# Causal linear attention with feed-forward on one core: score tiles without their upper-right quarter, two heads' keys stacked for the first 64 queries

## The chip, the cores and the metric

The kernel runs on one core of a Trainium2 chip. Its engines work side by side and are ordered by semaphores: TensorE (PE, matmuls; PEld are its weight loads), VectorE (DVE), ScalarE (ACT), GpSimd (POOL) and SyncE (SP, DMA issue). The metric is device time in microseconds (us) of one execution; less is better.

## What is computed

The input x has 16 sequences of 256 tokens with 128 features, all float32. A layer of linear attention and a feed-forward layer follow each other, each with layer norms and a residual. The change touches the attention, which has 16 heads of 8 features and works in chunks of 128 tokens; a sequence is two chunks:

```python
q = phi(proj(Wq, bq)); k = phi(proj(Wk, bk)); v = proj(Wv, bv)   # phi(x) = elu(x) + 1
mask = jnp.tril(jnp.ones((C, C), bool))                           # C = 128
def step(carry, inp):
    S, z = carry
    qi, ki, vi = inp
    scores = jnp.einsum('bqd,bkd->bqk', qi, ki)
    scores = jnp.where(mask, scores, jnp.zeros((), scores.dtype))
    num = jnp.einsum('bqk,bkd->bqd', scores, vi) + jnp.einsum('bqd,bde->bqe', qi, S)
    kcum = jnp.cumsum(ki, axis=1) + z[:, None, :]
    den = jnp.sum(qi * kcum, axis=-1, keepdims=True)
    out = num / den
    ...
```

So a query sees keys up to its own place in the chunk, and of the chunk before it only the sum S. Of a chunk's 128 x 128 scores, the quarter of the last 64 keys with the first 64 queries is masked as a whole.

## The kernel before

The 4096 tokens are 32 tiles of 128, in 8 groups of four tiles (a tile is a chunk). Each engine has one program, written out by hand; its order is fixed, and waits on semaphores tie the engines together. The loop over n from 1 to 6 mixes three groups: feed-forward of group n - 1 and the end of n - 2, attention of n, projections of n + 1. PE's order in the loop is in lines 1150 to 1179; before it stand groups 0 and 1 (lines 1120 to 1148), behind it the last group in two halves (lines 1181 to 1208).

For every tile c of a group there is this path:

- `scores(G, c)`, PE, line 1005: four matmuls, one for each quad g of four heads. The weights are the 32 rows of kT (keys) of the quad for the tile's 128 tokens, the moving side is qm, 32 rows by 512 columns: the queries four times, each time with only one head slot j left nonzero. The four row groups of 32 rows write four banks of `bank_s`, keys in the partitions, four heads x 128 queries in the columns. All 16 heads fill all of `bank_s`, and there is only one, so scores of the next tile wait for the mask of this one (`sm_ready`).
- `mask_scores(G, c)`, DVE, line 699: one multiplication of the four banks by the 0/1 mask `causal`, repeated for 16 heads, into one of two `sm` buffers: 128 partitions x 2048 elements.
- `numerators(G, c)`, PE, line 1027: for each head slot j and each quad g one matmul; weights `vpad`, the tile's 128 tokens by 32 columns, of which the 8 of head slot j hold values and the others zeros; moving side `sm` of that head, 128 columns; it accumulates over j into 32 partitions of `bank_o`. Four column tiles of PE. For the second chunk of a sequence a matmul with the state (line 1022) starts the sum.

`v_out(G)`, ACT, line 509, copies the values of a group from `bank_b` into `vpad` in four copies, one a tile. `accumulate_state` (line 983) reads the values back from `vpad`. The zeros in `vpad` come from two memsets on DVE at the start (lines 816 and 817), the mask from one select on POOL (line 335).

Other places that the prediction names: `transpose_rden` (PE, line 959) waits for `rden_wide` (ACT, line 523). ACT's order in the loop (lines 620 to 644) is normalise_x, xT_out, k_out, normalise_t, q_out, v_out, hT_out (line 549, which waits for PE's transposes of z, line 1052), qm_out, a table load with two silu, squares_u, widen_rden (rden_wide), and the rest. On PE, between the transposes of z and transpose_rden, stand numerators (n, 2), fc1 0 and 1, denominators, scores (n+1, 0) and fc1 2.

Of the kernel before, what the change touches and what calls it, by code (L numbers as in the profile page):

```python
# [7 lines left out]
P = 128  # L8
D = 128
H = 16  # L10
# [5 lines left out]
VT = JH * (P + DH)  # L16
# [9 lines left out]
def build(nc, x, Wq, bq, Wk, bk, Wv, bv, Wo, bo, gamma, beta, q1, s1, b1, q2, s2, b2, out):  # L26
# [9 lines left out]
    with ExitStack() as ctx:  # L36
        def sb(name, shape, dt=F32):
            return ctx.enter_context(nc.sbuf_tensor(name, shape, dt))
# [6 lines left out]
        causal = sb("causal", [P, P])  # L45
# [45 lines left out]
        vpad = [sb(f"vpad{i}", [P, TILES, VT]) for i in range(2)]  # L91
# [8 lines left out]
        sm = [sb(f"sm{i}", [P, H, P]) for i in range(2)]  # L100
# [43 lines left out]
        zeros_ready = sem("zeros_ready")  # L144
        w_in_psum = sem("w_in_psum")
# [131 lines left out]

        def score_bank(i):
            return bank_s[:, 4 * i:4 * i + 4, :].rearrange("p h q -> p (h q)")
# [41 lines left out]
        def _(pool):  # L321
# [13 lines left out]
            nc.gpsimd.affine_select(out=causal[:], in_=causal[:], compare_op=ALU.is_ge, fill=0.0, base=0,  # L335
                                    pattern=[[1, P]], channel_multiplier=-1).then_inc(masks_ready, 1)
            pool.wait_ge(ident_ready, 1)
            nc.gpsimd.tensor_scalar(cmat[:], ident[:], 1.0, -1.0 / P, ALU.mult, ALU.add).then_inc(cmat_ready, 1)

# [126 lines left out]
        def _(act):  # L466
# [32 lines left out]
            def v_out(G):  # L499
                act.wait_ge(v_in_psum, G + 1)  # L500
                if G < 2:
                    act.wait_ge(zeros_ready, 2)
                fourth(act, num_in_psum, G - 2, 3)
                for c in range(TILES):
                    dst = vpad[G % 2][:, c, :].rearrange("p (j r) -> p j r", j=JH)[:, :, 0:P]
                    dst = dst.rearrange("p j (g r) -> p j g r", g=QUADS)[:, :, :, 0:DH]
                    dst = dst.rearrange("p j g e -> p g j e")
                    src = bank_b[:, tile(c)].rearrange("p (g j e) -> p g j e", g=QUADS, j=JH)
                    last = nc.scalar.activation(dst, src, ACT.Copy)
                last.then_inc(v_ready, 1)  # L510
# [76 lines left out]
            use_exp()  # L587
            act.wait_ge(w_in_psum, 1)
# [77 lines left out]
        def _(dve):  # L666
# [25 lines left out]
            def mask_scores(G, c):  # L692
                k = 4 * G + c
                dve.wait_ge(scores_in_psum, k + 1)
                if k == 0:
                    dve.wait_ge(masks_ready, 2)
                if k >= 2:
                    dve.wait_ge(num_in_psum, k - 1)
                nc.vector.tensor_tensor(sm[c % 2][:], bank_s[:], causal[:, None, :].to_broadcast([P, H, P]),  # L699
                                        ALU.mult).then_inc(sm_ready, 1)  # L700
# [201 lines left out]
        def _(pe):  # L902
# [72 lines left out]
            def accumulate_state(G):  # L975
# [4 lines left out]
                for b in range(2):  # L980
                    v_rows = vpad[G % 2][:, 2 * b, :].rearrange("p (j r) -> p j r", j=JH)[:, :, 0:P]
                    v_rows = v_rows.rearrange("p j (g r) -> p j g r", g=QUADS)[:, :, :, 0:DH]
# [4 lines left out]
            def scores(G, c):  # L987
# [15 lines left out]
                for g in range(QUADS):  # L1003
                    rows = slice(32 * g, 32 * g + 32)
                    last = nc.tensor.matmul(bank_s[:, JH * g:JH * (g + 1), :].rearrange("p j q -> p (j q)"),  # L1005
                                            kT[G % 2][rows, tile(c)],
                                            qm[G % 2][rows, c, :, :].rearrange("p j q -> p (j q)"),
                                            start=True, stop=True)
                last.then_inc(scores_in_psum, 1)

            def numerators(G, c):
# [12 lines left out]
                pe.wait_ge(sm_ready, 4 * G + c + 1)  # L1024
                for j in range(JH):
                    for g in range(QUADS):
                        last = nc.tensor.matmul(bank_o[32 * g:32 * g + 32, tile(c)],  # L1027
                                                vpad[G % 2][:, c, j * P + 32 * g:j * P + 32 * g + 32],
                                                sm[c % 2][:, JH * g + j, :],
# [200 lines left out]
```

## Time and profile before

| what | us |
|---|---|
| three runs | 218.66, 219.98 (median), 222.77 |
| the profiled execution | 220.17 |
| its span, first to last instruction | 218.4 |
| PE, DVE, ACT, POOL busy in the span | 200.6, 175.5, 123.8, 113.2 |
| mean granted TensorE clock | 0.981 of full speed |

The span is what the rows below cover; 1.8 us of the execution lie around it. Busy time of PE is modelled, as its matmuls overlap. In the rows, L1005 is line 1005 of the kernel, `a<-b,c` names what is written and what is read, `x8` is a count of instructions, and the last brackets tell how long the engine idled before and what ended that.

### The profile page before, as it was taken

The page shows a single profiled execution, that of the slowest core. Times are in us where ns is not written, and L with a number is a line of the kernel's source. Part 1 is how long each engine was busy: PE and PEld are TensorE (multiplying, and loading weights), DVE is VectorE, ACT ScalarE, POOL GpSimd, SP SyncE. Part 2 cuts the span into 40 slices and gives each one's busy share as a digit, 9 for nine tenths or more (in the row PEclk, how much of TensorE's full clock was granted, in tenths as well). Part 3 has the DMA queues.
Part 4 walks back from the last instruction along what each step waited for, and adds up shares of the span by engine and source line. Part 5 has one row for each costly group of instructions (what it writes and reads, how often), then busy time and mean ns, then how long its engine had stood idle before and what let it go on. Part 6 is the DMA issues. An engine that isn't in the chain of part 4 may idle for free.

```text
span 218.4 us, 5418 instructions
## 1 busy us (share of the span) xinstructions
PE 200.6 (92%) x2040; PEld 135.5 (62%) x2040; DVE 175.5 (80%) x382; ACT 123.8 (57%) x313; POOL 113.2 (52%) x208
## 2 busy tenths in 40 slices
PE   6579998895999999999999999999999999998980
PEld 5454666462568556765676656955676567765970
DVE  6779996899489888989798978978798977977332
ACT  2175495156562786448771896278654881154641
POOL 3220550039323398455874388248845484386853
PEclk9889999998899999999999999999999999999998
DMA  5890000000000000100010001000010001000103
GB/s 144 198 274 10 3 3 3 3 0 0 0 3 2 3 0 3 50 3 2 3 48 3 0 0 53 0 3 0 3 50 5 0 3 48 5 0 3 48 0 96
DMA packets 8063, 5.85 MB, mean 27 GB/s; under 512 B 347, under 2 KB 7014, under 8 KB 8038
## 3 DMA queue, kind: packets, MB, share of 16 engines
q1 hardware_dynamic: 8016, 5.51, 9.0%
q8 instruction: 16, 0.26, 0.5%
q14 instruction: 9, 0.07, 0.1%
q10 hardware_dynamic: 22, 0.01, 0.0%
HBM read 3.41 MB, written 2.10 MB: 25 GB/s over the span
## 4 chain that ended last, share of the span: by engine, by line
PE 73%; DVE 14%; POOL 6%; issue 4%; ACT 2%; POOLq 0%; DVEq 0%; ACTq 0%
PE bank_s L1005 14%; PE bank_o L1027 12%; PE bank_a L1086 9%; PE bank_a L1074 6%; PE bank_b L1074 6%; DVE sm L699 5%; PE bank_a L934 3%; PE bank_c L1043 3%; PE bank_c L923 3%; PE bank_c L952 3%; PE bank_b L940 2%; PE bank_a L983 2%; PE bank_c L1052 2%; DVE t L773 2%; PE bank_b L915 2%
## 5 line engine op out<-in xcount | busy, mean ns | idle before, releaser
L699 DVE TENSOR_TENSOR sm<-bank_s,causal 128x2048 f32<-128x2048 f32 x32 | 73.1, 2284 | 9.2 <-PE bank_s L1005 8.9
L1005 PE MATMUL bank_s<-qm,kT 32*128 32x512 f32 x256 | 36.5, 639 | 2.7 <-DVE sm L699 1.3
L1027 PE MATMUL bank_o<-sm,vpad 128*32 128x128 f32 x1024 | 34.6, 276 | 0.0
L1086 PEld LDWEIGHTS bank_a<-w2c,act_h 128*128 128x128 f32 x224 | 26.1, 191 | 7.9 <-DVE state L745 3.8
L1027 PEld LDWEIGHTS bank_o<-sm,vpad 128*32 128x32 f32 x1024 | 26.0, 109 | 6.0 <-issue 3.3
L1086 PE MATMUL bank_a<-w2c,act_h 128*128 128x128 f32 x224 | 28.6, 281 | 0.8 <-ACT act_h L557 0.8
L400 POOL TENSOR_TENSOR qkcum<-qT,kcum 128x512 f32<-128x512 f32 x8 | 10.3, 1284 | 32.4 <-issue 18.5
L485 ACT ACTIVATE xnT<-bank_b 128x512 f32<-128x512 f32 x7 | 4.2, 597 | 26.5 <-PE bank_b L915 26.5
L387 POOL TENSOR_SCALAR tr<-t,r_t,nb_t 128x128 f32<-128x128 f32 x32 | 17.9, 571 | 0.4 <-POOL nb_t L380 0.2
L557 ACT ACTIVATE act_h<-bank_b,b1c 128x512 f32<-128x512 f32 (+1 forms) x16 | 10.5, 658 | 11.9 <-PE bank_b L1074 11.9
L1074 PE MATMUL bank_b<-hT,w1c 128*128 128x512 f32 (+1 forms) x32 | 17.1, 618 | 0.0
L1074 PE MATMUL bank_a<-hT,w1c 128*128 128x512 f32 x28 | 16.1, 658 | 0.7 <-ACT hT L549 0.7
L543 ACT ACTIVATE z<-t,r_t 128x128 f32<-128x128 f32 x32 | 10.3, 393 | 11.1 <-POOL r_t L367 11.1
L364 POOL TENSOR_SCALAR ve_t<-mv_t 128x4 f32<-128x4 f32 (+1 forms) x9 | 2.1, 233 | 23.6 <-DVE mv_t L673 23.6
L1005 PEld LDWEIGHTS bank_s<-qm,kT 32*128 32x128 f32 x256 | 10.1, 182 | 6.5 <-issue 3.1
L557 ACT ACTIVATE act_h<-bank_a,b1c 128x512 f32<-128x512 f32 x14 | 9.5, 680 | 5.0 <-PE bank_a L1074 5.0
L490 ACT ACTIVATE k_exp<-bank_c,cols 128x512 f32<-128x512 f32 x8 | 5.5, 687 | 11.7 <-PE bank_c L923 11.7
L355 POOL TENSOR_SCALAR ve_a<-mv_a 128x4 f32<-128x4 f32 (+1 forms) x9 | 1.8, 194 | 18.9 <-DVE mv_a L673 18.9
L565 ACT ACTIVATE sq_scrap<-u 128x128 f32<-128x128 f32 x32 | 9.4, 300 | 2.9 <-DVE u L789 2.7
L952 PEld LDWEIGHTS bank_c<-headsel,qkcum 128*128 128x128 f32 x64 | 8.7, 201 | 3.6 <-issue 3.6
L732 DVE TENSOR_SCALAR qm<-qT,jmask 128x512 f32<-128x512 f32 (+1 forms) x21 | 10.9, 571 | 0.0
L393 POOL TENSOR_TENSOR res<-tr,b2h_row 128x512 f32<-128x512 f32 (+1 forms) x9 | 10.3, 1146 | 0.8
(139 smaller groups left out, 416.5 us busy)
## 6 DMA issues: line engine op xcount, KB each, us to landing
y<-o_sb SPq DMA_DIRECT2D x7, 256.0 KB, 2.3
x_all<-L_attn_x SPq DMA_DIRECT2D x3, 256.0 KB, 2.9
q_sb<-L_ffn_fc_q SPq DMA_DIRECT2D x2, 256.0 KB, 4.8
s_row<-L_ffn_fc_scales SPq DMA_DIRECT2D x2, 256.0 KB, 6.7
y<-o_sb SPq DMA_DIRECT2D x2, 128.0 KB, 1.8
w_raw<-L_attn_Wk SPq DMA_DIRECT2D x1, 64.0 KB, 2.6
w_raw<-L_attn_Wq SPq DMA_DIRECT2D x1, 64.0 KB, 2.6
w_raw<-L_attn_Wv SPq DMA_DIRECT2D x1, 64.0 KB, 2.5
```

Source lines behind the costliest of these rows:

```text
L387: last = nc.gpsimd.tensor_scalar(tr[:, late(U), c, :], t[U % 4][:, c, :], r_t[:, 0, c:c + 1], nb_t[:, c:c + 1], ALU.mult, ALU.add)
L393: nc.gpsimd.tensor_tensor(res[:, late(U), part(U), :], tr[:, late(U), part(U), :], b2h_row[:, None, :].to_broadcast([P, size(U), D]), ALU. ...
L400: nc.gpsimd.tensor_tensor(qkcum[:], qT[G % 2][:], kcum[:], ALU.mult).then_inc(qkcum_ready, 1)
L543: last = nc.scalar.activation(z[:, c, :], t[U % 4][:, c, :], ACT.Copy, scale=r_t[:, 1, c:c + 1])
L557: nc.scalar.activation(act_h[:, i, span(U)], fc1_bank(U, i)[:, span(U)], ACT.Silu, bias=b1c[:, i:i + 1]).then_inc(act_ready, 1)
L699: nc.vector.tensor_tensor(sm[c % 2][:], bank_s[:], causal[:, None, :].to_broadcast([P, H, P]), ALU.mult).then_inc(sm_ready, 1)
L732: last = nc.vector.tensor_scalar(qm[G % 2][:, c0:, j, :], qT[G % 2][:].rearrange("p (t q) -> p t q", q=P)[:, c0:, :], jmask[:, j:j + 1], N ...
L952: last = nc.tensor.matmul(bank_c[:, c * H:(c + 1) * H], qkcum[:, tile(c)], headsel[:], start=True, stop=True)
L1005: last = nc.tensor.matmul(bank_s[:, JH * g:JH * (g + 1), :].rearrange("p j q -> p (j q)"), kT[G % 2][rows, tile(c)], qm[G % 2][rows, c, :, ...
L1027: last = nc.tensor.matmul(bank_o[32 * g:32 * g + 32, tile(c)], vpad[G % 2][:, c, j * P + 32 * g:j * P + 32 * g + 32], sm[c % 2][:, JH * g ...
L1074: nc.tensor.matmul(fc1_bank(U, i)[:, span(U)], w1c[:, tile(i)], hT[:, span(U)], start=True, stop=True).then_inc(fc1_in_psum, 1)
L1086: last = nc.tensor.matmul(fc2_bank(U)[:, tile(c)], act_h[:, i, tile(c)], w2c[:, i, :], start=i == 0, stop=i == FB - 1)
```

## The change

Each head's 128 x 128 scores are cut into blocks of 64 queries (HP = 64). The first 64 queries need only the first 64 keys: scores of 64 keys x 64 queries. Two heads' blocks are stacked in the 128 partitions: head slots 0 and 1 in partitions 0 to 63, slots 2 and 3 in 64 to 127. So a quad's bank holds two stacked blocks and four full ones (128 keys x the last 64 queries), six blocks of 64 columns, 384 of 512. The scores are 16 matmuls on tiles of 32 rows x 64 columns: eight of 128 moving columns (two heads), then eight of 256 (four heads, half the keys each). The mask takes in 1536 elements. The numerators are 8 matmuls for the first 64 queries (weights `vtwo`, values of the first 64 tokens of two heads stacked in the same way) and 16 for the last 64, all with 64 moving columns. `v_out` makes three copies: two of 64 partitions into `vtwo`, one of all four tiles into `vpad`, which gets a layout of its own (a head slot every 520 columns). ACT zeroes `vtwo` once at the start, and POOL builds the mask with three selects behind `cmat`.

```diff
-VT = JH * (P + DH)
+HP = P // 2
+BLOCKS = 2 + JH
+STEP = GT + DH
...
-        causal = sb("causal", [P, P])
+        causal = sb("causal", [P, BLOCKS, HP])
...
-        vpad = [sb(f"vpad{i}", [P, TILES, VT]) for i in range(2)]
+        vpad = [sb(f"vpad{i}", [P, JH * STEP]) for i in range(2)]
+        vtwo = sb("vtwo", [P, 2, 2 * STEP + 2 * DH])
...
-        sm = [sb(f"sm{i}", [P, H, P]) for i in range(2)]
+        sm = [sb(f"sm{i}", [P, QUADS, BLOCKS, HP]) for i in range(2)]
...
+        def stagger(rows, j0, n):
+
+            return rows[:, j0 * DH:j0 * DH + n * STEP].rearrange("p (i f) -> p i f", f=STEP)[:, :, 0:GT].rearrange(
+                "p i (t f) -> p i t f", f=JH * DH)[:, :, :, 0:DH]
+
+        def slot(rows, i, c, g):
+            start = i * GT + c * P + g * JH * DH
+            return rows[:, start:start + JH * DH]
...
-            nc.gpsimd.affine_select(out=causal[:], in_=causal[:], compare_op=ALU.is_ge, fill=0.0, base=0,
-                                    pattern=[[1, P]], channel_multiplier=-1).then_inc(masks_ready, 1)
             pool.wait_ge(ident_ready, 1)
             nc.gpsimd.tensor_scalar(cmat[:], ident[:], 1.0, -1.0 / P, ALU.mult, ALU.add).then_inc(cmat_ready, 1)
+            pool.wait_ge(cmat_ready, 1)
+            for k, rows in enumerate((slice(0, HP), slice(HP, P))):
+                pool.wait_ge(masks_ready, 1 + k)
+                nc.gpsimd.affine_select(out=causal[rows, 0:2, :], in_=causal[rows, 0:2, :], compare_op=ALU.is_ge,
+                                        fill=0.0, base=0, pattern=[[0, 2], [1, HP]],
+                                        channel_multiplier=-1).then_inc(masks_ready, 1)
+            pool.wait_ge(masks_ready, 3)
+            nc.gpsimd.affine_select(out=causal[:, 2:BLOCKS, :], in_=causal[:, 2:BLOCKS, :], compare_op=ALU.is_ge,
+                                    fill=0.0, base=HP, pattern=[[0, JH], [1, HP]],
+                                    channel_multiplier=-1).then_inc(masks_ready, 1)
...
-                for c in range(TILES):
-                    dst = vpad[G % 2][:, c, :].rearrange("p (j r) -> p j r", j=JH)[:, :, 0:P]
-                    dst = dst.rearrange("p j (g r) -> p j g r", g=QUADS)[:, :, :, 0:DH]
-                    dst = dst.rearrange("p j g e -> p g j e")
-                    src = bank_b[:, tile(c)].rearrange("p (g j e) -> p g j e", g=QUADS, j=JH)
-                    last = nc.scalar.activation(dst, src, ACT.Copy)
-                last.then_inc(v_ready, 1)
+                if G < 2:
+                    act.wait_ge(vtwo_zeroed, 1)
+                src = bank_b[:].rearrange("p (t j e) -> p j t e", j=JH, e=DH)
+                nc.scalar.activation(stagger(vtwo[0:HP, G % 2, :], 0, 2), src[0:HP, 0:2, :, :], ACT.Copy)
+                nc.scalar.activation(stagger(vtwo[HP:P, G % 2, :], 2, 2), src[0:HP, 2:4, :, :], ACT.Copy)
+                nc.scalar.activation(stagger(vpad[G % 2][:], 0, JH), src, ACT.Copy).then_inc(v_ready, 1)
...
             use_exp()
+            nc.scalar.activation(vtwo[:].rearrange("p b f -> p (b f)"),
+                                 ones[:, 0:1].to_broadcast([P, 4 * STEP + 4 * DH]), ACT.Copy,
+                                 scale=0.0).then_inc(vtwo_zeroed, 1)
...
                 if k == 0:
-                    dve.wait_ge(masks_ready, 2)
+                    dve.wait_ge(masks_ready, 4)
...
-                nc.vector.tensor_tensor(sm[c % 2][:], bank_s[:], causal[:, None, :].to_broadcast([P, H, P]),
-                                        ALU.mult).then_inc(sm_ready, 1)
+                nc.vector.tensor_tensor(sm[c % 2][:].rearrange("p g b q -> p g (b q)"),
+                                        bank_s[:].rearrange("p (g j) q -> p g (j q)", g=QUADS)[:, :, 0:BLOCKS * HP],
+                                        causal[:].rearrange("p b q -> p (b q)")[:, None, :].to_broadcast(
+                                            [P, QUADS, BLOCKS * HP]), ALU.mult).then_inc(sm_ready, 1)
...
-                    v_rows = vpad[G % 2][:, 2 * b, :].rearrange("p (j r) -> p j r", j=JH)[:, :, 0:P]
-                    v_rows = v_rows.rearrange("p j (g r) -> p j g r", g=QUADS)[:, :, :, 0:DH]
+                    v_rows = stagger(vpad[G % 2][:], 0, JH)[:, :, 2 * QUADS * b:2 * QUADS * b + QUADS, :]
...
-                for g in range(QUADS):
-                    rows = slice(32 * g, 32 * g + 32)
-                    last = nc.tensor.matmul(bank_s[:, JH * g:JH * (g + 1), :].rearrange("p j q -> p (j q)"),
-                                            kT[G % 2][rows, tile(c)],
-                                            qm[G % 2][rows, c, :, :].rearrange("p j q -> p (j q)"),
-                                            start=True, stop=True)
+
+                banks = bank_s[:].rearrange("p (g j) q -> p g (j q)", g=QUADS)
+                for h in range(2):
+                    for g in range(QUADS):
+                        rows = slice(32 * g, 32 * g + 32)
+                        nc.tensor.matmul(banks[h * HP:(h + 1) * HP, g, 0:2 * HP], kT[G % 2][rows, c * P:c * P + HP],
+                                         qm[G % 2][rows, c, 2 * h:2 * h + 2, 0:HP], start=True, stop=True,
+                                         tile_position=(32 * g, h * HP))
+                for h in range(2):
+                    for g in range(QUADS):
+                        rows = slice(32 * g, 32 * g + 32)
+                        last = nc.tensor.matmul(banks[h * HP:(h + 1) * HP, g, 2 * HP:BLOCKS * HP],
+                                                kT[G % 2][rows, c * P + h * HP:c * P + (h + 1) * HP],
+                                                qm[G % 2][rows, c, :, HP:P], start=True, stop=True,
+                                                tile_position=(32 * g, h * HP))
                 last.then_inc(scores_in_psum, 1)
...
                 pe.wait_ge(sm_ready, 4 * G + c + 1)
+                for i in range(2):
+                    for g in range(QUADS):
+                        nc.tensor.matmul(bank_o[32 * g:32 * g + 32, c * P:c * P + HP], slot(vtwo[:, G % 2, :], i, c, g),
+                                         sm[c % 2][:, g, i, :], start=i == 0 and not after_state, stop=i == 1,
+                                         skip_group_check=True)
                 for j in range(JH):
                     for g in range(QUADS):
-                        last = nc.tensor.matmul(bank_o[32 * g:32 * g + 32, tile(c)],
-                                                vpad[G % 2][:, c, j * P + 32 * g:j * P + 32 * g + 32],
-                                                sm[c % 2][:, JH * g + j, :],
+                        last = nc.tensor.matmul(bank_o[32 * g:32 * g + 32, c * P + HP:(c + 1) * P],
+                                                slot(vpad[G % 2][:], j, c, g), sm[c % 2][:, g, 2 + j, :],
                                                 start=j == 0 and not after_state, stop=j == JH - 1,
                                                 skip_group_check=True)
                 last.then_inc(num_in_psum, 1)
```

## Rows read from the trace of the kernel before

**Rows 1.** The page, part 1: busy us (share of the span) x instructions.
```profile
PE 200.6 (92%) x2040; PEld 135.5 (62%) x2040; DVE 175.5 (80%) x382; ACT 123.8 (57%) x313; POOL 113.2 (52%) x208
```

**Rows 2.** Windows: stretch, its length, each engine's busy us, PEclk the granted clock.
```profile
30.00:48.00 18.00, 16.36 (x214) 10.34 (x206) 15.57 (x36) 9.09 (x19) 3.71 (x7) 1.00 0.01 2
48.00:63.80 15.80, 13.24 (x124) 8.05 (x116) 11.59 (x20) 9.25 (x20) 9.10 (x15) 0.89 0.00 1
...
87.61:111.41 23.80, 23.80 (x255) 15.81 (x254) 20.61 (x45) 15.63 (x39) 14.42 (x26) 1.00 0.04 13
```

**Rows 3.** The chain that ended last, a steady stretch: start us, us, what.
```profile
98.51 0.89 PE bank_b L940 x8
99.40 1.07 PE bank_s L1005 x8
...
101.06 1.01 PE bank_o L1027 x32
...
103.98 0.80 PE bank_c L952 x8
```

**Rows 4.** Lines 1027 and 1005, all calls: duration ns min/median/max, starts, shape.
```profile
L1027 PEld LDWEIGHTS bank_o<-sm,vpad x1024: 106/110/110, 23.9 to 196.3; 128*32 128x32 f32 x171
L1027 PE MATMUL bank_o<-sm,vpad x1024: 272/273/297, 23.9 to 196.4; 128*32 128x128 f32 x171
...
L1005 PEld LDWEIGHTS bank_s<-qm,kT x256: 181/182/184, 16.6 to 191.4; 32*128 32x128 f32 x128
L1005 PE MATMUL bank_s<-qm,kT x256: 587/625/692, 16.6 to 191.8; 32*128 32x512 f32 x128
```

**Rows 5.** The same view in two windows: line 1027, 77.30:77.42; line 1005, 33.2:33.3.
```profile
L1027 PEld LDWEIGHTS bank_o<-sm,vpad x10: 106/109/110, 77.2 to 77.3; 128*32 128x32 f32 x10
L1027 PE MATMUL bank_o<-sm,vpad x8: 272/285/297, 77.2 to 77.3; 128*32 128x128 f32 x8
...
L1005 PEld LDWEIGHTS bank_s<-qm,kT x4: 181/181/181, 33.2 to 33.3; 32*128 32x128 f32 x4
L1005 PE MATMUL bank_s<-qm,kT x4: 662/692/692, 33.3 to 33.3; 32*128 32x512 f32 x4
```

**Rows 6.** Groups of DVE instructions by line and shape: busy us, mean ns.
```profile
L699 DVE TENSOR_TENSOR sm<-bank_s,causal 128x2048 f32<-128x2048 f32 x32 | 73.1, 2284 | 9.2 <-PE bank_s L1005 8.9
...
L753 DVE TENSOR_TENSOR oT<-bank_o,rdT 128x512 f32<-128x512 f32 x7 | 4.8, 690 | 2.7 <-PE bank_o L1027 2.7
```

**Rows 7.** Timeline of a steady stretch, from v_out to transpose_rden: start us, us.
```profile
99.72 0.78 ACT L509 ACTIVATE vpad<-bank_b 128x128 f32<-128x128 f32 x4
...
101.09 0.60 ACT L549 ACTIVATE hT<-bank_c 128x512 f32<-128x512 f32 x1 [0.59 <-PE bank_c L1052]
...
106.03 0.62 ACT L523 ACTIVATE rden_wide<-rden 128x512 f32<-128x512 f32 x1
...
106.70 0.42 PEld L959 LDWEIGHTS bank_c<-ident,rden_wide 128*128 128x128 f32 x4 [0.63 <-ACT rden_wide L523]
```

**Rows 8.** Masks in the chain at start and end; the timeline's wait at 51.39.
```profile
30.83 2.30 DVE sm L699
...
189.00 2.19 DVE sm L699
...
51.39 0.66 PE L1052 MATMUL bank_c<-ident,z 128*128 128x128 f32 x4 [1.87 <-ACT z L543]
```

**Rows 9.** Setup in the timeline; ACT's copy of 256 elements by line and shape.
```profile
1.31 1.87 DVE L816 MEMSET vpad<- 128x2176 f32 x1 [1.31 <-PEq L1220]
...
4.69 0.20 ACT L584 ACTIVATE scrap<-expo 128x1 f32<-128x1 f32 x1
...
6.71 0.60 ACT L589 ACTIVATE wT<-bank_s 128x512 f32<-128x512 f32 x1 [1.81 <-PE bank_s L1117]
6.90 0.20 POOL L343 TENSOR_SCALAR ve_x<-mv_x 128x4 f32<-128x4 f32 x1 [3.96 <-DVE mv_x L673]
...
L535 ACT ACTIVATE ktok<-bank_a 128x256 f32<-128x256 f32 x8 | 3.0, 377 | 1.3 <-PE bank_a L972 1.3
```

More of the change, by code:

```diff
@@ L144, in build @@
         zeros_ready = sem("zeros_ready")
+        vtwo_zeroed = sem("vtwo_zeroed")
         w_in_psum = sem("w_in_psum")
```

## The prediction, made before the changed kernel was run

> **What bounds the kernel now.** I read the page's busy times first [rows 1]: TensorE (PE) 92%, VectorE (DVE) 80%, ScalarE (ACT) 57%. A busy PE can hide waits, so next come the stretches [rows 2]. In a steady one of 23.80 us, one group of four tiles, PE is busy all of it, and the record holds 255 matmuls; five stretches like it run from 63.8 to 182.8. From 30 to 48 PE and DVE both have gaps. Then the chain that ended last, in order of time: in the steady stretches it is PE and nothing else, and a scores call stands in it with 1.07 us, a numerators call with 1.01 [rows 3]. Between 30 and 51, and again near 189, masking instructions of DVE stand in it at 2.2 to 2.3 us each [rows 8]. So there are two regimes: in the middle the change is worth what it does to PE, at both ends also what it does to the mask.
>
> **The price of a column and of a weight load.** Each fp32 matmul of the code is two instructions, a load and a matmul each (256 score matmuls for 32 calls of four). A matmul of 128 columns takes 273 ns and one of 512 takes 587 at its shortest [rows 4]: 314 ns for 384 columns, 0.82 ns a column. So 64, 128, 256 and 512 columns stream in 52, 105, 210 and 419 ns. A scores call streams two passes of 512 on four row tiles at once: 838 ns, which leaves 0.23 of its 1.07 us for the first load, the stagger of the tiles and the change of shape. A numerators call streams eight rounds (four head slots, two passes) of 128 on four column tiles: 840 ns, rest 0.17.
>
> **Scores after the change.** Eight tiles (four row groups, two column halves) stream two passes of 128 and two of 256: 630 ns, if all eight run side by side. The rest stays near 0.21 us: the first load has 64 columns and not 128 (loads go from 110 ns for 32 columns to 182 for 128 [rows 4], so some 50 ns less), four more tiles have to start (four start within 0.1 us in the second of rows 5's windows, so up to 0.03 more), and there are two more rounds. Sum 0.84 us, saving 0.23. Bounds: if the two column halves of a row group take turns, 1260 ns stream and a call costs 1.42 (0.35 more); if nothing but the columns counted, 0.80.
>
> **Numerators after.** Two slots of stacked keys and four of full keys, two passes, 64 columns: twelve rounds of 52 ns make 630, plus 0.17 and four more round starts of some 3 ns: 0.81 us, saving 0.20. No row shows a matmul of 64 columns. From below, a round is bounded by its load: the denominators (line 952) have 16 columns, and eight of them take 0.80 us against 0.89 for project_v's eight of 128 (line 940) [rows 3], so there the load of 128 weights sets the pace, 100 ns; a load of 32 is a quarter, 25 ns, under the 52. From above: a round of four now takes about 110 ns, 27 ns a pair, and if that were the price of a pair and not of its columns, 48 pairs would cost 1.31 + 0.14 = 1.45 us, 0.44 more than now. I take the columns: in the first 0.12 us after 77.30 eight matmuls and ten loads are in flight together, and right after a mask released it, PE had four matmuls and four loads of scores begun within 0.1 us [rows 5]. The new calls need 17 (numerators) and 26 ns (scores) a pair; that this rate holds for 48 pairs on end no row shows, which is why the other end stays in the range.
>
> In the Trainium skill, "TensorE: Matmul & The Clock Gate", Part 3 (The mechanism), weights are said to load beside running matmuls only where the row groups differ. The numerators use all rows in every tile, and their loads run beside matmuls all the same [rows 5], so the trace speaks against it here. By that rule a round would be load plus columns, 25 + 52 ns.
>
> **Mask.** 2048 elements take 2284 ns and 512 take 690 [rows 6]: 1.04 ns an element, so 1536 take 690 + 1064 = 1.75 us, saving 0.53 a call. Bounds: nothing (the cut rows read no faster) and a plain quarter, 0.57; I take 0.53, from two rows of the same kind.
>
> **v_out on ACT.** Four copies of 128 take 0.78 us [rows 7]. The new three are 256 (377 ns [rows 9]) twice, on 64 partitions, and 512 (0.60, as hT [rows 7]): 1.35 end to end. By the slope of these two a copy of 128 takes 0.27, four of them 1.07, and they run in 0.78, so they overlap by 0.1 at each of three joints: the new copies take 1.15 to 1.35, 0.37 to 0.57 more. I take 0.4.
>
> **What of the PE saving reaches the end.** In a steady group ACT runs from hT at 101.09 to rden_wide, which ends at 106.65, and transpose_rden starts at 106.70, its load released by rden_wide [rows 7]. PE gets there at the same moment, with no slack. In that stretch PE has one numerators call (n, 2) and one scores call (n+1, 0): their 0.43 us turn into a wait for rden_wide. The start of the stretch, hT, moves with scores(n, 3), 0.23, but v_out ahead of it on ACT is 0.4 longer and has 0.59 of idle time behind it [rows 7], so 0.19 is left. Counted in full: scores (n, 1) and (n, 2), numerators (n, 0), (n, 1) and (n, 3). A group gains 0.46 + 0.60 + 0.19 = 1.25 us, five groups 6.25. The mask gains nothing here: DVE is not in the chain.
>
> **The start.** In the chain up to 51.39 stand scores (0,0) and (0,1), masks (0,2) and (0,3), scores (1,0), numerators (0,3), masks (1,1) and (1,2), each followed by work that does not change: 3 x 0.23 + 4 x 0.53 + 0.20 = 3.0 us. PE's wait of 1.87 us at 51.39 [rows 8] stays, since PE comes earlier by about as much; so does the stretch with a mean granted clock of 0.89 around it [rows 2]. Behind it one scores and one numerators call, 0.43, before 63.8. **The end:** masks (7,1) and (7,2) are in the chain (the one at 189.00 [rows 8]), 1.06, then one or two of the last PE calls: 1.4 in all. **Setup:** vpad is 96 columns shorter, each memset 1.87 us [rows 9] for 2176, both on the path: 0.17. Nothing is charged for the zeroing of vtwo (2112 elements, some 1.9 us by the slope of 377 and 598 ns), which fits ACT's gap from 4.89 to 6.71, nor for the extra mask selects, as POOL idles 3.96 us before 6.90 [rows 9]; uncovered they would cost up to 1 us together.
>
> **Sum.** 6.25 + 3.0 + 0.43 + 1.4 + 0.17 = 11.25 us off the profiled execution's own 220.17 us (span 218.4, 1.8 around it): 208.9. The median of the runs shown is 219.98, the same within 0.1%. I say 209.0.
>
> **Rivals.**
> (a) New waits eat more of the middle. DVE's 20.61 us in 23.80 [rows 2] and ACT's chain leave little room; if a group gains only 0.45, the sum is 0.8 x 5 = 4 us worse: 213. For it: waits for ACT with no slack; against: the mask frees DVE by 2.1 us a group. Chance 0.12.
> (b) The change doesn't do what it says on PE: the two halves of a row group take turns. Scores cost 0.35 more, numerators 0.20 less. A group then gives back 0.58 (0.09 on the five calls counted above, 0.35 ahead of hT, 0.15 behind it), 2.9 in all; at both ends scores eat what the masks give. 223. For it: no row shows two column tiles on one row group of 32; against: four column tiles on all rows do run side by side. Chance 0.08.
> (c) The other side: PE is paced by pairs, not by columns, in the numerators above all, where 32 pairs become 48. It decides from about 23 ns a pair on: 48 x 23 + 0.14 = 1.24 us is 0.23 dearer, three times a group, and that is the 0.65 that the scores give. At 27 a group loses 1.5 (3 x 0.44 for the numerators counted, less 0.12 for scores, and 0.32 net behind hT), 7.6 in five groups; the ends lose what their masks gain. 228. For it: each call runs at 27 to 32 ns a pair today; against: rows 5. Chance 0.10.
> In the Trainium skill's "TensorE: Matmul & The Clock Gate", Part 1 ("Wait — 56ns, not 53.3ns?"), a sequencer without hardware decode spends some 62 ns on a matmul; 32 of them would then need 1.98 us, and the trace has them in 1.01, so that floor is not in force here; by it a numerators call would take 3 us.
> (d) Loads do not run beside matmuls of their row group: 12 rounds of 77 ns, numerators 0.11 dearer, scores about even. The middle loses some 2.5, the ends win 2.5 to 3 with their masks: 220. Against: rows 5. Chance 0.02.
>
> **How the numbers follow.** Forecast 0.68, its own range 205.5 to 212.5. It is low if transpose_rden's wait is shorter than I think, and high if v_out costs its upper bound. With 0.12, 0.08, 0.10 and 0.02 for the rivals, a range from 204.5 to 217.5 holds the forecast and (a), some 0.80. By 2% (about 4.4 us, about what a measurement of this kernel can tell): faster is the forecast with nearly all of (a), 0.79; within 2% (b), (d) and the rest of (a), 0.11; slower (c), 0.10.
>
> **What would show it.** Scores near 0.84 and numerators near 0.81 us in the chain, the mask near 1.75, steady stretches near 22.5 us, a wait of PE for rden_wide of 0.3 to 0.5 us in each, v_out near 1.2. Numerators at or above 1.0 us would speak for (c) or (d), scores at 1.4 for (b). A steady stretch under 22.2 or over 23.2 would make the middle's sum wrong.

## The result, and the profile after

The changed kernel takes 210.52 us (median of four runs, 207.79 to 212.43), the one before 220.5 on the same chip: a ratio of 0.949, 95% interval 0.934 to 0.964. The ratio takes the fast runs alone (here 209.48 and 207.79), so it is not that of the two medians. The forecast was 209.0, range 204.5 to 217.5. The profiled execution took 209.48 us, its span 207.8. Run again in the experiments below, the changed kernel had a median of 208.49 us and a ratio of 0.950 (0.945 to 0.955).

First the page, part 1, as in [rows 1], and TensorE's granted clock in 40 slices of the span:

```profile
PE 188.1 (91%) x3320; PEld 136.5 (66%) x3320; DVE 158.2 (76%) x382; ACT 129.6 (62%) x306; POOL 116.0 (56%) x210
...
PEclk9999999997999999999999999999999999999998
```

PE and DVE lost 12.5 and 17.3 us of busy time, ACT gained 5.8. The 7 in the tenth slice of the clock comes back in the last group of experiments.

The new instructions, by line: durations (ns min/median/max), starts, shape. They answer to [rows 4] and [rows 6].

```profile
L1032 PEld LDWEIGHTS bank_s<-qm,kT x512: 127/130/132, 15.9 to 180.6; 32*64 32x64 f32 x171
L1032 PE MATMUL bank_s<-qm,kT x512: 267/278/319, 16.0 to 180.7; 32*64 32x128 f32 x171
...
L1038 PE MATMUL bank_s<-qm,kT x512: 374/374/374, 16.2 to 181.0; 32*64 32x256 f32 x171
...
L1065 PE MATMUL bank_o<-sm,vpad x1024: 219/219/219, 23.0 to 185.6; 128*32 128x64 f32 x171
...
L722 DVE TENSOR_TENSOR sm<-bank_s,causal x32: 1722/1750/1759, 17.3 to 181.5; 128x1536 f32<-128x1536 f32 x32
```

A matmul of 64 columns takes 219 ns, one of 256 takes 374: 0.81 ns a column, near the 0.82 of before. Two windows in the steady part, each as long as a group, in the columns of [rows 2]:

```profile
59.38:82.19 22.81, 22.31 (x425) 15.96 (x413) 18.40 (x45) 16.09 (x38) 14.28 (x26) 1.00 0.02 5
82.19:105.00 22.81, 22.32 (x426) 15.98 (x415) 18.40 (x45) 16.09 (x38) 14.34 (x26) 1.00 0.05 14
```

A group takes 22.81 us where it took 23.80, and PE, which was busy in all of it before, now idles 0.5 us in it. The view of waits for five groups (59.38 to 173.44) says for whom. Columns: who waited for whom, us in total, times, the longest. Before, this view is empty for PE.

```profile
PE bank_c L984 <- ACT rden_wide L543: 1.4, 5, 0.3
PE bank_a L1111 <- ACT hT L569: 1.1, 5, 0.2
```

PE's timeline of one such group, from scores (n+1, 0) to fc1 3:

```profile
97.90 0.47 PE L1032 MATMUL bank_s<-qm,kT 32*64 32x128 f32 x16
98.17 0.64 PE L1038 MATMUL bank_s<-qm,kT 32*64 32x256 f32 x16
98.74 1.13 PE L1111 MATMUL bank_a<-hT,w1c 128*128 128x512 f32 x2
100.15 0.66 PE L984 MATMUL bank_c<-ident,rden_wide 128*128 128x128 f32 x4 [0.28 <-ACT rden_wide L543]
100.64 0.39 PE L1055 MATMUL bank_o<-qT,state 128*128 128x128 f32 x2
100.96 0.43 PE L1060 MATMUL bank_o<-sm,vtwo 128*32 128x64 f32 x16
101.21 0.63 PE L1065 MATMUL bank_o<-sm,vpad 128*32 128x64 f32 x32
101.77 1.12 PE L1111 MATMUL bank_b<-hT,w1c 128*128 128x512 f32 x2
```

A scores call runs from 97.90 to 98.74, 0.84 us (1.07 before); the matmuls of a numerators call from 100.96 to 101.77, 0.81 us (1.01 before, [rows 3]). ACT's timeline of the same group, beside [rows 7]:

```profile
93.28 0.38 ACT L528 ACTIVATE vtwo<-bank_b 64x256 f32<-64x256 f32 x1
93.67 0.38 ACT L529 ACTIVATE vtwo<-bank_b 64x256 f32<-64x256 f32 x1
94.05 0.60 ACT L530 ACTIVATE vpad<-bank_b 128x512 f32<-128x512 f32 x1
94.55 0.59 ACT L569 ACTIVATE hT<-bank_c 128x512 f32<-128x512 f32 x1
...
99.48 0.61 ACT L543 ACTIVATE rden_wide<-rden 128x512 f32<-128x512 f32 x1
```

v_out holds ACT for 1.27 us before hT can start (0.78 before), and the 0.59 us of idle time ahead of hT is gone: ACT has no gap from k_exp at 89.81 to rden_wide.

By the prediction's borders, the two profiles differ like this (us). The first border is the start of the first transposes of z, 51.39 before [rows 8]. The steady part begins with scores (2, 1), five groups on it ends with scores (7, 1), at 182.73 before and 173.03 after. First the line of scores (2, 1) before, then both lines of after:

```profile
63.74 1.14 PE L1005 MATMUL bank_s<-qm,kT 32*128 32x512 f32 x8
...
47.04 0.66 PE L1089 MATMUL bank_c<-ident,z 128*128 128x128 f32 x4 [2.03 <-ACT z L563]
58.95 0.47 PE L1032 MATMUL bank_s<-qm,kT 32*64 32x128 f32 x16
```

| stretch | before | after | gain | forecast |
|---|---|---|---|---|
| start to the first transposes of z | 51.39 | 47.04 | 4.35 | 3.17 |
| from there to the steady groups | 12.35 | 11.91 | 0.44 | 0.43 |
| five steady groups | 118.99 | 114.08 | 4.91 | 6.25 |
| behind them | 35.71 | 34.73 | 0.98 | 1.40 |
| span | 218.4 | 207.8 | 10.7 | 11.25 |

### The profile page after: what moved, and what is told of

It reads as the page before. It is cut to its first block, busy times and chain, and to the rows that moved or that the text cites. A ratio compares the mean times of both kernels' runs of the same rounds, so it can differ in the third digit from the quotient of the medians.

```text
span 207.8 us, 7974 instructions
## 1 busy us (share of the span) xinstructions
PE 188.1 (91%) x3320; PEld 136.5 (66%) x3320; DVE 158.2 (76%) x382; ACT 129.6 (62%) x306; POOL 116.0 (56%) x210
## 4 chain that ended last, share of the span: by engine, by line
PE 42%; ACT 21%; DVE 17%; issue 10%; POOL 7%; POOLq 0%; DVEq 0%; ACTq 0%
PE bank_a L1123 10%; PE bank_b L1111 4%; DVE sm L722 4%; ACT sq_scrap L585 4%; PE bank_c L1080 3%; ACT z L563 3%; PE bank_c L948 3%; PE bank_s L1038 3%; PE bank_o L1065 3%; PE bank_s L1032 3%; PE bank_o L1060 2%; PE bank_a L1007 2%; PE bank_c L984 2%; ACT hT L569 2%; PE bank_a L1111 2%
## 5 line engine op out<-in xcount | busy, mean ns | idle before, releaser
L722 DVE TENSOR_TENSOR sm<-bank_s,causal 128x1536 f32<-128x1536 f32 x32 | 55.9, 1747 | 6.6 <-PE bank_s L1038 6.6
L1038 PE MATMUL bank_s<-qm,kT 32*64 32x256 f32 x512 | 20.4, 374 | 0.0
L1065 PE MATMUL bank_o<-sm,vpad 128*32 128x64 f32 x1024 | 20.2, 219 | 0.0
L408 POOL TENSOR_SCALAR tr<-t,r_t,nb_t 128x128 f32<-128x128 f32 x32 | 17.4, 556 | 0.4 <-POOL nb_t L401 0.2
L1032 PE MATMUL bank_s<-qm,kT 32*64 32x128 f32 x512 | 15.2, 293 | 1.7 <-DVE kT L730 0.9
L1065 PEld LDWEIGHTS bank_o<-sm,vpad 128*32 128x32 f32 x1024 | 16.7, 110 | 0.0
L1060 PE MATMUL bank_o<-sm,vtwo 128*32 128x64 f32 x512 | 13.8, 225 | 0.0
L1060 PEld LDWEIGHTS bank_o<-sm,vtwo 128*32 128x32 f32 x512 | 8.6, 109 | 4.8 <-issue 2.2
L778 DVE TENSOR_TENSOR oT<-bank_o,rdT 128x512 f32<-128x512 f32 (+1 forms) x9 | 5.7, 631 | 7.7 <-PE bank_o L1065 7.6
```

What stands on the lines that cost most here:

```text
L408: last = nc.gpsimd.tensor_scalar(tr[:, late(U), c, :], t[U % 4][:, c, :], r_t[:, 0, c:c + 1], nb_t[:, c:c + 1], ALU.mult, ALU.add)
L722: nc.vector.tensor_tensor(sm[c % 2][:].rearrange("p g b q -> p g (b q)"), bank_s[:].rearrange("p (g j) q -> p g (j q)", g=QUADS)[:, :, 0:B ...
L1032: nc.tensor.matmul(banks[h * HP:(h + 1) * HP, g, 0:2 * HP], kT[G % 2][rows, c * P:c * P + HP], qm[G % 2][rows, c, 2 * h:2 * h + 2, 0:HP], ...
L1038: last = nc.tensor.matmul(banks[h * HP:(h + 1) * HP, g, 2 * HP:BLOCKS * HP], kT[G % 2][rows, c * P + h * HP:c * P + (h + 1) * HP], qm[G % ...
L1060: nc.tensor.matmul(bank_o[32 * g:32 * g + 32, c * P:c * P + HP], slot(vtwo[:, G % 2, :], i, c, g), sm[c % 2][:, g, i, :], start=i == 0 and ...
L1065: last = nc.tensor.matmul(bank_o[32 * g:32 * g + 32, c * P + HP:(c + 1) * P], slot(vpad[G % 2][:], j, c, g), sm[c % 2][:, g, 2 + j, :], st ...
```

## The experiments

For each run the timeline gives the start of the transposes of z in each group, and so a length for each stretch (us). "End" is from the sixth group's transposes to the end.

| kernel | to first z | first group | each of four steady | end | span |
|---|---|---|---|---|---|
| before | 51.39 | 25.21 | 23.80 | 46.64 | 218.4 |
| after | 47.04 | 23.66 | 22.81 | 45.80 | 207.8 |
| after_again | 47.70 | 21.98 | 22.81 | 45.75 | 206.7 |
| short_mask | 49.72 | 25.22 | 23.80 | 46.69 | 216.8 |
| extra_mask | 51.20 | 24.61 | 22.82 | 46.45 | 213.5 |
| no_vtwo | 47.49 | 26.42 | 22.49 | 45.48 | 209.3 |
| wide_num1 | 47.14 | 23.88 | 22.82 | 45.62 | 207.9 |
| wide_num0 | 47.59 | 25.42 | 23.01 | 45.76 | 210.8 |
| vtwo_late | 47.52 | 25.22 | 22.48 | 45.43 | 208.1 |
| widen_first | 47.67 | 21.98 | 22.31 | 45.26 | 204.1 |
| late_widen2 | 47.78 | 21.98 | 22.03 | 44.98 | 202.9 |
| late_widen_fill | 47.09 | 21.98 | 22.03 | 44.98 | 202.2 |
| after_fill | 47.71 | 21.98 | 22.81 | 45.76 | 206.7 |
| before_widen | 50.96 | 25.22 | 23.78 | 46.84 | 218.2 |

The steady column agrees to 0.01 us between the profiles of the changed kernel; the first group is where runs of one kernel differ. **after_again** is the yardstick:

> The changed kernel once more, as the yardstick of the others on the same chip: a ratio of 0.94 to 0.96 to the kernel before, steady stretches of 22.8 us.

Measured: 208.49 us (207.85 to 209.54), ratio 0.950, steady stretch 22.81.

### Mask and matmuls apart

**short_mask**, the kernel before with the mask alone made shorter:

```diff
-nc.vector.tensor_tensor(sm[c % 2][:], bank_s[:], causal[:, None, :].to_broadcast([P, H, P]),
-                        ALU.mult)
+nc.vector.tensor_tensor(sm[c % 2][:].rearrange("p (g j) q -> p g (j q)", g=QUADS)[:, :, 0:3 * P],
+                        bank_s[:].rearrange("p (g j) q -> p g (j q)", g=QUADS)[:, :, 0:3 * P],
+                        causal3[:, None, :].to_broadcast([P, QUADS, 3 * P]), ALU.mult)
```

> The kernel before, its matmuls untouched, but the mask multiplies only three of each quad's four head slots (1536 elements); the fourth slot's scores are left out, its place in sm stays zero. By the prediction's terms the mask is worth 4 x 0.53 us at the start and 1.06 at the end, 3.2 us in all, and nothing in the middle: steady stretches stay at 23.80. Rival: mask and matmuls share the gain (the start gained 4.35 us where 3.2 to 3.6 were forecast, so either may be worth more than its term alone); then the start gains 2.5 us or more here. If DVE also paced the middle, the steady stretches would fall below 23.6.

Measured: 217.37 us (216.45 to 219.72), ratio 0.990 (0.986 to 0.994). The start gained 1.67 us (forecast term 2.1), the end nothing (46.69 after 46.64, forecast term 1.06), the steady stretch nothing, as expected.

**extra_mask**, the changed kernel with DVE kept about as long as before:

```diff
+nc.vector.tensor_tensor(junk[:], bank_s[:].rearrange("p (g j) q -> p g (j q)", g=QUADS)[:, :, 0:96],
+                        causal[:].rearrange("p b q -> p (b q)")[:, None, 0:96].to_broadcast([P, QUADS, 96]), ALU.mult)
 nc.vector.tensor_tensor(sm[c % 2][:].rearrange("p g b q -> p g (b q)"),
...
```

> The changed kernel with a second multiplication of 384 elements (to a buffer that nobody reads) ahead of each mask, so that DVE needs about 2.28 us a tile as before: the change's matmuls without its shorter mask. By the prediction DVE is not in the chain of the middle: steady stretches stay at 22.8, start and end lose 2.1 and 1.1 us, 3.2 in all. Rival: in the changed kernel the mask of tile (n+1, 0) ends only 0.26 us before the numerators (n, 3) that need it, so the shorter mask is what lets PE keep its gain; then each steady stretch grows by 0.25 to 0.3 us and the total loss is 4.5 us.

Measured: 215.65 us (212.49 to 216.85). The steady stretch is 22.82. Its window (columns as in [rows 2]) shows DVE 1.7 us busier than after, and nothing longer:

```profile
75.80:98.62 22.82, 22.32 (x418) 15.97 (x410) 20.14 (x49) 16.10 (x38) 14.36 (x25) 1.00 0.05 15
```

So the rival of a mask that holds PE in the middle falls. It rested on a misreading: numerators (n, 3) wait for the mask of their own tile, not for the next group's. The end lost 0.70 us. The start lost 3.50, but from 33 to 36 and from 36 to 39 this run's granted clock was 0.59 and 0.84, which no other profile here has there, so that number is an upper bound. From the first q (at 14.42 to 14.46 in all four profiles) to 33.5, about where the mask of (1, 0) begins, the clock was full in all four kernels, and their timelines of DVE can be compared: before, that mask starts at 34.47, and then

short_mask:

```profile
30.86 1.76 DVE L707 TENSOR_TENSOR sm<-bank_s,causal 128x1536 f32<-128x1536 f32 x1 [0.62 <-PE bank_s L1014]
33.96 1.76 DVE L707 TENSOR_TENSOR sm<-bank_s,causal 128x1536 f32<-128x1536 f32 x1 [0.57 <-PE bank_s L1014]
```

extra_mask (the mask begins with its additional part):

```profile
30.28 0.53 DVE L723 TENSOR_TENSOR junk<-bank_s,causal 128x384 f32<-128x384 f32 x1
...
33.62 0.56 DVE L723 TENSOR_TENSOR junk<-bank_s,causal 128x384 f32<-128x384 f32 x1 [0.61 <-PE bank_s L1042]
```

after_again:

```profile
29.57 1.76 DVE L722 TENSOR_TENSOR sm<-bank_s,causal 128x1536 f32<-128x1536 f32 x1
32.48 1.76 DVE L722 TENSOR_TENSOR sm<-bank_s,causal 128x1536 f32<-128x1536 f32 x1 [0.62 <-PE bank_s L1038]
```

The first column is the one to read. Of mask (0, 3), which starts at 30.83 before [rows 8], the shorter masks alone move nothing (30.86, and DVE now waits 0.62 us for the scores), the matmuls alone 0.55 us, both 1.26. Of mask (1, 0): 0.51 alone, 0.85 alone, 1.99 together. At the end it is 0, 0.2 and 0.9. What one engine saves by itself is partly spent waiting for the other, and both together save more than the sum of the two.

### What holds back the middle

**no_vtwo** takes the two copies out of v_out:

```diff
-nc.scalar.activation(stagger(vtwo[0:HP, G % 2, :], 0, 2), src[0:HP, 0:2, :, :], ACT.Copy)
-nc.scalar.activation(stagger(vtwo[HP:P, G % 2, :], 2, 2), src[0:HP, 2:4, :, :], ACT.Copy)
```

> The changed kernel without v_out's two copies into vtwo, which stays zero (the local part of the first 64 queries is left out); all matmuls stay. If the gain that is missing in the middle (0.985 us a group instead of 1.25) is held by ACT, whose work from k_lin to rden_wide has no gap now, each steady stretch falls by 0.4 to 0.5 us, PE's waits for hT (0.21 us) and rden_wide (0.28 us) go, and the total falls by 2 to 2.5 us. Rival: PE itself is the bound of the middle and its numerators and scores are simply worth less there; then the stretches stay at 22.8 and the total within 0.5 us.

Measured: 208.92 us (207.55 to 211.11). The steady stretch is 22.49: 0.32 us a group, 1.3 in the four, and 0.3 at the end. The wait for hT is gone; the wait for rden_wide, expected to go too, stays:

```profile
PE bank_c L982 <- ACT rden_wide L541: 0.9, 4, 0.2
```

ACT's copies did hold the middle, with somewhat less than expected; the total hides it, since this run's first group took 26.42 us.

**wide_num1** and **wide_num0** put one of the four numerators calls back to the old matmuls (here wide_num1; wide_num0 has `c == 0`):

```diff
+if c == 1 and 1 <= G <= 6:
+    for j in range(JH):
+        for g in range(QUADS):
+            last = nc.tensor.matmul(bank_o[32 * g:32 * g + 32, tile(c)], slot(vpad[G % 2][:], j, c, g),
+                                    sm[c % 2][:, g, 1 + j:3 + j, :].rearrange("p b q -> p (b q)"),
...
```

> The changed kernel, but numerators (n, 1) of groups 1 to 6 in the old form: 16 matmuls of 128 columns instead of 24 of 64 (on scores of other queries: the local part of these tiles is left out). The call grows by 0.20 us. By the prediction's step, numerators (n, 1) count in full: each steady stretch grows by 0.20 us, to 23.0. By the reading of the trace since, ACT's work from k_lin on sets the time there and PE waits 0.21 us for hT behind it: stretches stay within 0.05 us of 22.81, and the wait for hT goes.

> The same with numerators (n, 0) of groups 1 to 6 in the old form. They stand ahead of the projections that ACT's work begins with, so both readings say that each steady stretch grows by 0.20 us, to 23.0. If it stays at 22.8, something else than PE sets the time there too.

Measured, in the window of one steady group of wide_num1:

```profile
71.01:93.83 22.82, 22.52 (x402) 16.07 (x394) 18.41 (x45) 16.11 (x38) 14.35 (x25) 1.00 0.05 14
```

The same of wide_num0:

```profile
73.01:96.02 23.01, 22.52 (x402) 16.07 (x394) 18.42 (x45) 16.09 (x38) 14.30 (x25) 1.00 0.05 14
```

Both give PE the same 0.20 us more of work (22.52 after 22.32). In numerators (n, 0) it lengthens the group by 0.20, in numerators (n, 1) by 0.01: there it takes the place of PE's wait for hT. Each is a single profile, but the steady column is exact enough to tell 0.20 from 0.

**vtwo_late** moves the copies to a place where ACT waits:

```diff
+def vtwo_out(G):
+    act.wait_ge(v_ready, G + 1)
+    for h in range(2):
+        last = nc.scalar.activation(stagger(vtwo[h * HP:(h + 1) * HP, G % 2, :], 2 * h, 2),
+                                    stagger(vpad[G % 2][0:HP, :], 2 * h, 2), ACT.Copy)
+    last.then_inc(vtwo_ready, 1)
...
 rdT_out(n + 1)
+vtwo_out(n + 1)
 silu(n - 1, 3)
```

> The changed kernel, but from group 2 on the two copies into vtwo leave v_out: ACT makes them later, from the first 64 rows of vpad, behind rdT_out, where it waits about 1.5 us for fc1 3; the numerators of the next group wait for them. If v_out's length is what ACT's chain pays for, this gains what leaving the copies out gains: 0.4 to 0.5 us a group, 2 to 2.5 us in all. If the copies there delay silu 3 and with it the next group, the gain is under 1 us.

Measured: 209.6 us (206.09 to 209.85), steady stretch 22.48, the same as without the copies. (Here the copies for two of the four head slots read other columns of vpad, so the local part of the first 64 queries is changed; shapes and durations are not.) The cover behind rdT_out holds; the first group took 25.22.

**widen_first** changes only the order of two of ACT's jobs:

```diff
+widen_rden(n + 1)
 if n >= 2:
     squares_u(n - 2)
-widen_rden(n + 1)
```

> The changed kernel, but ACT spreads the inverse denominators (rden_wide) ahead of the four squares of u and not behind them. PE's wait of 0.28 us ahead of transpose_rden goes, but the mask of tile (n+1, 0) then releases the numerators (n, 3) only about 0.2 us earlier than they start now: 0.2 us a group, 1 us in all. If ACT's own length is all that counts, nothing is gained, since ACT does the same work in another order.

Measured: 205.83 us (204.71 to 209.78), ratio 0.937 (0.931 to 0.943). The steady stretch is 22.31: 0.50 us a group, two and a half times what was expected, and more than the wait of 0.28 us that is gone. From fc1 2 to transpose_rden:

```profile
97.17 1.13 PE L1111 MATMUL bank_a<-hT,w1c 128*128 128x512 f32 x2
98.14 0.60 PE L984 MATMUL bank_c<-ident,rden_wide 128*128 128x128 f32 x4
```

From start to start these take 0.97 us, and 1.41 in the changed kernel (98.74 to 100.15): the wait costs 0.44. The view counts it from the modelled end of fc1 2, which overlaps the next matmuls where nothing waits, and so shows less. Nothing behind transpose_rden takes the gain back. Only the wait for hT is left. **before_widen** makes the same edit in the kernel before:

> The kernel before with only rden_wide ahead of the squares. There PE reached transpose_rden at the moment that rden_wide was done, and no stretch had a wait of PE: the steady stretch stays at 23.80 us (23.7 to 23.8), where the same edit took 0.50 us a group from the changed kernel. If ACT's order already cost PE time before the change, the stretch falls by 0.2 us or more.

Measured: 219.91 us, steady stretch 23.78. The same order cost 0.02 us a group before the change and 0.50 behind it: the wait is the change's own. **late_widen2** has both edits, its copies taken from `vpad[G % 2][0:HP, 2 * h * STEP:]` so that they fill vtwo as the original does:

> The changed kernel with both edits to ACT's order: vtwo copied late from vpad (with the slots in the columns of the original) and rden_wide ahead of the squares. With rden_wide ahead alone a steady stretch took 22.31 us and PE's only wait in it was 0.21 us for hT, behind v_out. If v_out's length still holds that, the stretch falls by 0.2 to 0.3 us to 22.0 to 22.1, and the total ends about 1 us below that kernel. If both edits had removed the same wait, it stays at 22.3.

Measured: 204.62 us (203.47 to 205.58), ratio 0.930 (0.927 to 0.934). The window of a steady group:

```profile
69.75:91.78 22.03, 22.03 (x418) 16.06 (x410) 18.40 (x45) 16.17 (x38) 14.31 (x25) 1.00 0.05 15
```

PE is busy in all of it again, and its view of waits is empty. A group now gains 23.80 - 22.03 = 1.77 us.

### The spread of the first group

Of the nine profiles of kernels with the changed matmuls and no fill (below), the first group takes 21.98 us in three and 23.66 to 26.42 in six. The granted clock tells them apart. Windows of 3 us (the number ahead of the last two is the clock), in after_again:

```profile
45.00:48.00 3.00, 0.97 (x51) 0.81 (x42) 3.00 (x4) 1.96 (x6) 2.84 (x4) 1.00 0.00 0
48.00:51.00 3.00, 2.31 (x10) 1.12 (x9) 2.63 (x4) 2.57 (x4) 2.92 (x6) 1.00 0.03 5
```

The same in the profile of after:

```profile
45.00:48.00 3.00, 0.66 (x5) 0.42 (x4) 3.00 (x4) 1.58 (x6) 2.76 (x6) 1.00 0.00 0
48.00:51.00 3.00, 2.62 (x4) 1.31 (x5) 1.96 (x3) 2.97 (x5) 3.00 (x5) 0.65 0.02 5
```

And in no_vtwo, from 48 on:

```profile
48.00:51.00 3.00, 2.31 (x5) 1.04 (x4) 2.42 (x4) 2.33 (x3) 3.00 (x5) 0.50 0.03 5
51.00:54.00 3.00, 3.00 (x9) 1.80 (x8) 0.00 (x0) 1.73 (x4) 1.87 (x3) 0.50 0.00 0
54.00:57.00 3.00, 3.00 (x36) 1.75 (x37) 1.34 (x2) 0.63 (x1) 0.00 (x0) 0.50 0.00 0
```

0.50 is 1.2 GHz, 1.00 is 2.4. In after, PE's wait of 2.03 us for z, before the first transposes of z, stands ahead of the fall; the same wait stands in after_again, where no fall follows. **after_fill** (on the changed kernel) and **late_widen_fill** (on late_widen2) put four matmuls into it:

```diff
 if n == 1:
+    pe.wait_ge(k_read, 3)
+    for _ in range(4):
+        nc.tensor.matmul(bank_c[:, 0:2 * P], ident[:], ones[:], start=True, stop=True)
     transpose_z(n - 1)
```

> The changed kernel with only those four matmuls more. If PE's wait near 46 us brings the fall of the clock, the runs lie near 208 (the 207.85 to 208.6 of its best ones) without those of 210 to 212 that it had before; if not, the spread of 207.8 to 212.4 stays.

> The same, with four more matmuls of 256 columns (identity by ones, into bank_c, overwritten afterwards) in PE's wait of 2.03 us ahead of the first transposes of z, near 46 us. In four profiles of kernels with the changed matmuls the granted clock fell to 0.5 right after this wait, for 2 to 8 us, and in two it did not; the stretch of the first group was 21.98 us without the fall and 23.7 to 26.4 with it. If the wait is what brings the fall, there is none here, the stretch is near 22.0 less the gain of the ACT edits, and the runs lie within 0.5 us of each other. If not, falls and spread stay, and the time is that of the kernel without the fill or up to 0.3 us above it.

Measured: after_fill 207.83 us (six runs, 207.72 to 208.42), ratio 0.946 (0.944 to 0.948); late_widen_fill 203.88 us (six runs, 203.82 to 204.55), ratio 0.928 (0.926 to 0.930). In the timeline of after_fill the four matmuls fit the wait and delay nothing:

```profile
45.61 1.99 PE L1207 MATMUL bank_c<-ones,ident 128*128 128x256 f32 x8
47.71 0.65 PE L1089 MATMUL bank_c<-ident,z 128*128 128x128 f32 x4
```

The six runs of each filled kernel spread by 0.7 us, the eight of the changed kernel without the fill by 4.6 (207.79 to 212.43). after_again ran on another chip than the filled kernels; but on theirs late_widen2 without the fill spread by 2.1 us (203.47 to 205.58) and the kernel before by 4.4, so the chip alone does not steady a kernel. PE's idle time in this wait brings the fall, in most runs but not in all, and the fall explains most of that spread. In the Trainium skill, "TensorE: Matmul & The Clock Gate", Part 1 ("What's actually happening"), the array's clock follows how busy PE has been of late; with and without the fill, these runs agree. late_widen_fill is the best version here: 16 us below the kernel before and 4 below the changed one at its best.

## Why the prediction was right, and which steps failed

**The calls.** Scores 0.84 us (forecast 0.84), numerators 0.81 (0.81), mask 1.75 (1.75). The sum of columns and passes held, and rivals (b), (c) and (d) fall with it: eight tiles of 32 rows by 64 columns run side by side, and 48 pairs on four column tiles need 0.81 us, 17 ns a pair. The 3 ns for a round's start in the sum for the numerators stand in no row; without them it is 0.80.

In the Trainium skill, "TensorE: Matmul & The Clock Gate", Part 1 ("Wait — 56ns, not 53.3ns?"), back-to-back matmuls never start within some 25 ns of each other, however few their columns. An estimate from that floor is 1.2 us for 48 pairs. The trace, with 17 ns a pair on four tiles, differs, and the measurement decides.

**The steady group** is the step that failed: 0.98 us instead of 1.25. The prediction counted the numerators (n, 0), (n, 1) and (n, 3) in full and gave scores (n, 3) 0.19, as if ACT's chain began at hT. It begins at k_exp, which project_k releases, and has no gap from there to rden_wide. Between project_k and hT stand both numerators (n, 1) and scores (n, 3), 0.43 us together, and all that ACT could give was its idle time ahead of hT less the growth of v_out. v_out grew by 0.49 us, not 0.4: 0.59 - 0.49 = 0.10. Then 0.46 (scores (n, 1), (n, 2)) + 0.40 (numerators (n, 0), (n, 3)) + 0.10 = 0.96, close to 0.98. wide_num1 shows that numerators (n, 1) count for nothing and wide_num0 that (n, 0) count in full; for scores (n, 3) this is argued, not tried alone. That 0.43 us behind hT turn into waits was right in kind: PE waits 0.28 us for rden_wide and 0.21 for hT. With ACT's two jobs moved, a group gains 1.77 us; four scores and four numerators calls at the forecast's prices make 4 x 0.43 = 1.72.

**Rival (a)**, new waits in the middle, was the right direction with too large a size: it had a group lose 0.8 us against the forecast, and it lost 0.27.

**The start.** Forecast 3.0 + 0.17, measured 4.35. The first q (the first phi_q on DVE) starts at 14.42 us before and at 13.81 after, 0.61 earlier. Of this 0.43 is not the change's: at 10 to 12 us the granted clock was 0.50 before and 1.00 after. In before_widen, which does the same as the kernel before up to there, it was 1.00 too. The first q in before_widen, then in after:

```profile
13.99 0.68 DVE L719 SCALAR_TENSOR_TENSOR qT<-q_exp,q_lin 128x512 f32<-128x512 f32 x1
...
13.81 0.68 DVE L744 SCALAR_TENSOR_TENSOR qT<-q_exp,q_lin 128x512 f32<-128x512 f32 x1
```

The other 0.18 fits the memsets' 0.17: each is shorter (1.79 after 1.87 us [rows 9]). With the clock at 0.50 nothing of it comes through: the first q of after_again starts at 14.46, after a wait of 0.57 us for q_lin. From first q to the first transposes of z the change gains 3.74 us, 0.7 more than forecast. The term 4 x 0.53 for masks alone was too high for the mask by itself (1.67 in short_mask), and the step of adding terms of two engines was too low for both.

**Behind it**, 0.43 forecast and 0.44 measured. Both profiles hold a fall of the clock there (0.89 from 48 to 63.8 before [rows 2], 0.89 from 44.0 to 59.4 after), so it hides no gain; without it, in after_again, that part is 1.7 us shorter. **The end** came out at 0.98 (forecast 1.4). The sum had masks worth 1.06 there: alone they are worth nothing, the matmuls alone 0.2, and only both together 0.9. The zeroing of vtwo took 1.95 us (forecast 1.9), more than the gap of 1.82 us that the prediction gave it, but wT, next on ACT, waited for PE until 8.01 (7.21 in after_again). The three selects on POOL took 2.84 us. Both were hidden, as forecast. The first row is the two short selects by line, the others are from the timeline:

```profile
L353 POOL TENSOR_SCALAR_AFFINE_SELECT causal<-causal x2: 287/1212/2136, 3.0 to 3.3; 64x128 f32<-64x128 f32 x2
...
5.55 0.42 POOL L357 TENSOR_SCALAR_AFFINE_SELECT causal<-causal 128x256 f32<-128x256 f32 x1
6.70 0.20 POOL L364 TENSOR_SCALAR ve_x<-mv_x 128x4 f32<-128x4 f32 x1 [0.74 <-DVE mv_x L696]
```

POOL still idles 0.74 us behind them (3.96 before).

The profiled execution came within 0.5 us of the forecast partly by luck, as errors of opposite sign met: 1.3 us too much in the middle and 0.4 at the end, 1.2 too little at the start, of which 0.4 came by the clock. The median of four runs, 210.52, lies 1.5 us above the forecast; two of the four took more than 211 us, the spread that the fill removed.

## What to carry to other kernels

When the bounding engine gets faster, look for the other engine that has work from one handoff to a later one with no gap between: of all that the fast engine saves between those two handoffs, only the other's idle time comes through, so count each saving in its own window and move jobs of the second engine out of it (here 0.78 us a group, by two edits of order). Do not add up savings on two engines that take turns, measure them together. And when runs of one kernel spread by more than 1%, compare the granted clock behind each long wait of PE; work that costs nothing in that wait can steady it.

## What the runs showed of the hardware that was not expected

- Of two selects of one shape on POOL, 64 partitions by 128 columns, the first took 0.29 us and the second, on the upper 64 partitions, 2.14 (0.29 and 2.14 again in after_again); one over 128 partitions by 256 columns took 0.42. Why the second is so long was not tried.
- An ACT copy of 64 partitions by 256 columns takes as long as one of 128 partitions by 256 (376 ns both), so half the partitions save nothing.
- After one and the same wait of 2.03 us the granted clock fell in some executions and not in others, for some 3 us (after) to 10 us (no_vtwo); a first group cost 0 to 4.4 us more by it. What decides it in a single run was not tried.
